# Rotary products taken from the PSUM bank, and a cast moved to ScalarE, in a transformer block

**Profiler page.** One profiled execution on the slowest core, in us unless ns is written; L12 is line 12 of the kernel. 1 busy time (PEld: TensorE's weight loads), 2 busy tenths in 40 slices (PEclk: granted clock), 3 DMA queues, 4 the chain that ended last, 5 costly groups with the idle time before them and its releaser, 6 DMA issues.

```text
span 410.2 us, 5836 instructions; the slowest of 8 cores (405.6 to 410.2 us)
## 1 busy us (share of the span) xinstructions
PE 390.2 (95%) x1960; PEld 291.2 (71%) x1960; DVE 243.3 (59%) x461; ACT 241.4 (59%) x527; POOL 141.8 (35%) x144
## 2 busy tenths in 40 slices
PE   1989979989999999999999999999999999999996
PEld 1568568645687657676554888888888888888885
DVE  3698978997988888878889574662301311111013
ACT  1355868898999999899976384574442122222220
POOL 3133975563779185830654400030314000000000
PEclk9999989998999999999999999999999999999999
DMA  7997555343251525264634580000000110000002
GB/s 204 304 298 241 146 138 118 82 112 83 62 123 41 141 66 119 50 136 130 185 127 141 194 245 12 0 0 2 1 2 0 42 62 0 0 2 0 0 2 103
DMA packets 21290, 38.08 MB, mean 93 GB/s; under 512 B 3960, under 2 KB 7546, under 8 KB 20428
## 3 DMA queue, kind: packets, MB, share of 16 engines
q1 hardware_dynamic: 18060, 31.41, 28.8%
q10 hardware_dynamic: 3200, 6.29, 4.7%
HBM read 23.50 MB, written 2.17 MB: 63 GB/s over the span
## 4 chain that ended last, share of the span: by engine, by line
PE 84%; DVE 6%; DMA 3%; issue 2%; POOL 1%; SPq 1%; ACT 1%; ACTq 0%; DVEq 0%; POOLq 0%
PE banks L970 21%; PE banks L977 21%; PE banks L380 9%; PE banks L456 7%; PE banks L472 6%; PE banks L487 6%; PE banks L404 5%; PE banks L392 5%; DMA x_res<-in_x 2%; DVE h_b L1586 1%; DVE h_t_lo L1404 1%; DMA q_stack<-q_stack 1%; PE banks L357 1%; PE banks L507 1%; POOL h_t_lo L1932 1%
## 5 line engine op out<-in xcount | busy, mean ns | idle before, releaser
L1474 DVE TENSOR_REDUCE neg_max<-banks 128x1 f32<-128x512 f32 x128 | 83.6, 682 | 17.4 <-PE banks L456 16.5
L1829 DVE TENSOR_TENSOR act_t_lo<-act,act_t_hi 128x512 fp32r<-128x512 f32 x32 | 22.6, 705 | 113.8 <-ACT act_t_hi L1319 113.8
L1065 ACT ACTIVATE banks<-banks,neg_max 128x512 f32<-128x512 f32 x128 | 85.2, 668 | 6.3 <-DVE neg_max L1474 5.8
L1058 ACT ACTIVATE probs<-banks 128x512 f32<-128x512 f32 x128 | 71.1, 601 | 14.4 <-PE banks L472 12.2
L1311 ACT ACTIVATE act<-banks,vecs 128x512 f32<-128x512 f32 x32 | 22.0, 688 | 97.7 <-PE banks L970 93.1
L456 PE MATMUL banks<-k_stack,q_stack 97*128 97x512 f32 x128 | 49.4, 417 | 3.4 <-issue 2.4
L970 PE MATMUL banks<-h_t_hi,w_hi 128*128 128x512 f32 x128 | 50.3, 393 | 0.5 <-POOL h_t_lo L1932 0.5
L970 PE MATMUL banks<-h_t_hi,w_lo 128*128 128x512 f32 x128 | 49.9, 390 | 0.0
L970 PE MATMUL banks<-h_t_lo,w_hi 128*128 128x512 f32 x128 | 49.8, 389 | 0.0
L977 PE MATMUL banks<-w_hi,act_t_lo 128*128 128x512 f32 x128 | 49.8, 389 | 0.0
L977 PE MATMUL banks<-w_hi,act_t_hi 128*128 128x512 f32 x128 | 49.8, 389 | 0.0
(11 more groups left out here) (147 smaller groups left out, 708.5 us busy)
## 6 DMA issues: line engine op xcount, KB each, us to landing
ada<-in_ada_w SPq DMA_DIRECT2D x4, 1024.0 KB, 11.2
w<-in_ff_w ACTq DMA_DIRECT2D x4, 1024.0 KB, 6.8
o<-recip_scratch SPq DMA_DIRECT2D x32, 64.0 KB, 2.1
w<-in_ff_w SPq DMA_DIRECT2D x2, 1024.0 KB, 8.5
out<-x_res SPq DMA_DIRECT2D x8, 256.0 KB, 2.1
q_stack<-part_hi SPq DMA_DIRECT2D x28, 64.0 KB, 2.0
k_stack<-part_hi SPq DMA_DIRECT2D x28, 64.0 KB, 2.0
q_stack<-q_stack SPq DMA_DIRECT2D x7, 256.0 KB, 3.1
```

Source lines behind the costliest of these rows:

```text
L1058: nc.scalar.activation(probs(u, s)[:, hh, :], second_bank(u, i)[0][:], ACT.Exp).then_inc(exp_done, 1)
L1065: nc.scalar.activation(first[i % 3][:], first[i % 3][:], ACT.Exp, bias=neg_max[:, half, i:i + 1], accum_out=sums[:, half, i:i + 1]).then_i ...
L1474: nc.vector.tensor_reduce(neg_max[:, half, i:i + 1], first[i % 3][:], AX_X, ALU.max, negate=True).then_inc(max_done, 1)
L1829: nc.vector.tensor_tensor(act_t[1][:, j % RING, :], act32[:, j % 2, :], f32(act_t[0][:, j % RING, :]), ALU.subtract).then_inc(act_lo_done, 1)
```

**Starting point.**

- Median of 3 runs: 412.02 us (411.5 to 413.26)
- Profiled execution, first to last instruction of its slowest core: 410.2 us
- Spans of the 8 cores in it: 405.6 to 410.2 us
- TensorE (PE) busy: 390.2 us, 95%
- VectorE (DVE) busy: 243.3 us, 59%
- ScalarE (ACT) busy: 241.4 us, 59%
- GpSimd (POOL) busy: 141.8 us, 35%
- TensorE's share of the chain that ended last: 84%
- TensorE idle in 50 to 60 us, in 60 to 80 us, in 110 to 140 us: 2.54, 0.40 and 0.00 us
- VectorE and ScalarE busy in 110 to 140 us: 25.0 and 28.5 us

**Reference program.**

```python
h = ada_norm(x, cond, ln1_g, ln1_b, ada1_w, ada1_b)
q = split_heads(h @ wq + bq)
k = split_heads(h @ wk + bk)
v = split_heads(h @ wv + bv)
# rotary, on pairs of neighbouring columns (xe even, xo odd):
#   re = xe * cos - xo * sin;  ro = xo * cos + xe * sin
q, k = rotary(q), rotary(k)
attn = softmax(where(mask, q @ k.T / sqrt(32), -inf))
x = x + merge_heads(attn @ v) @ wo + bo
h = ada_norm(x, cond, ln2_g, ln2_b, ada2_w, ada2_b)
return x + gelu(h @ ff_w1 + ff_b1) @ ff_w2 + ff_b2
```

**Change tried.** In units 1 to 3 VectorE used to read a projected tile from PSUM once (adding the bias, and scaling the queries), then shuffled the neighbours of the copy and multiplied that by the sine, while GpSimd multiplied the copy by the cosine and added. Now VectorE shuffles straight from PSUM, multiplies (bank + bias) by the cosine straight from PSUM, and multiplies (shuffled + bias of the neighbour) by the sine; GpSimd only adds. The scale of the queries is spread over the two tables, as its square root. All three instructions stand together in `rotate_bank`, at places in VectorE's program shown in the diff. In unit 0, tile 0 goes the same way on VectorE; ScalarE no longer copies it, and casts the four rotated tiles to their high parts, which VectorE did before. VectorE shuffles tile 1 before it computes the low part of tile 0, and rotates tile 2 before the low part of tile 1.

```diff
--- before.py
+++ after.py
@@ -49,7 +49,7 @@
 
 VECS, VEC_COLS = {}, 0
 for _name, _cols in (("ada1_b", 2 * KC), ("ada2_b", 2 * KC), ("ln1_g", KC), ("ln1_b", KC), ("ln2_g", KC), ("ln2_b", KC),
-                     ("bq", KC), ("bk", KC), ("bv", KC), ("ff_b1", NF), ("cond", KC * B)):
+                     ("bq", KC), ("bk", KC), ("bq_pairs", KC), ("bk_pairs", KC), ("bv", KC), ("ff_b1", NF), ("cond", KC * B)):
     VECS[_name] = slice(VEC_COLS, VEC_COLS + _cols)
     VEC_COLS += _cols
 
@@ -199,7 +199,7 @@
         row_in = [sem(f"row_in{i}") for i in range(2)]
         w_in = {(w, i): sem(f"{w}_in{i}") for w in ("wq", "wk", "wv") for i in range(2)} | {("wo", 0): sem("wo_in")}
         w_hi_done, w_lo_done = sem("w_hi_done"), sem("w_lo_done")
-        const_set, cond_set, bq_scaled = sem("const_set"), sem("cond_set"), sem("bq_scaled")
+        const_set, cond_set = sem("const_set"), sem("cond_set")
         ada_done, ada_copied, ada_t_done = sem("ada_done"), sem("ada_copied"), sem("ada_t_done")
         ada_sum_done, gain_done, scaled_bias_done, norm_ready = sem("ada_sum_done"), sem("gain_done"), sem("scaled_bias_done"), sem("norm_ready")
         rows_in = [sem(f"rows_in{i}") for i in range(2)]
@@ -1074,11 +1074,15 @@
                 if n == 1 and j < 2:
                     for arrived in start_stacked:
                         act.wait_ge(arrived, STACKED_START)
-                if n == j == 0:
-                    act.wait_ge(bq_scaled, 1)
+                if n == 0 and j == 1:
+                    act.wait_ge(raw_done, 1)
                 name, m = "bq" if j % 2 == 0 else "bk", 2 * half + j // 2
-                nc.scalar.activation(raw_tile(n, j), qk_bank(n, j)[:], ACT.Identity, scale=SCALE if j % 2 == 0 else 1.0,
-                                     bias=column(name, m)).then_inc(raw_done, 1)
+                nc.scalar.activation(raw_tile(n, j), qk_bank(n, j)[:], ACT.Identity, bias=column(name, m)).then_inc(raw_done, 1)
+
+            def hi_qk(j):
+
+                act.wait_ge(rot_done, j + 1)
+                nc.scalar.activation(part_tile(0, j), raw_tile(0, j), ACT.Copy).then_inc(part_hi_done, 1)
 
             def o_hi(u, half, g):
                 act.wait_ge(o_done, 2 * u + g + 1)
@@ -1130,18 +1134,22 @@
                 norm_start(2)
                 norm_start(3)
                 weight_half_hi('wv', 0)
-                raw_qk(0, 0, 0)
                 raw_qk(0, 0, 1)
                 weight_half_hi('wq', 1)
+                hi_qk(0)
+                raw_qk(0, 0, 2)
                 weight_half_hi('wk', 1)
-                raw_qk(0, 0, 2)
+                hi_qk(1)
                 raw_qk(0, 0, 3)
                 put(0, 0)
                 put(1, 0)
                 put(0, 1)
                 sums_of_exps(0, 0, 0, 1)
                 put(1, 1)
-                sums_of_exps(0, 0, 2, 3, 4, 5, 6, 7, 8)
+                hi_qk(2)
+                sums_of_exps(0, 0, 2, 3, 4, 5, 6, 7)
+                hi_qk(3)
+                sums_of_exps(0, 0, 8)
                 copy_conditioned(1, 0)
                 sums_of_exps(0, 0, 9, 10, 11, 12)
                 weight_half_hi('wv', 1)
@@ -1403,52 +1411,60 @@
                 dve.wait_ge(h_hi_done, c + 1)
                 nc.vector.tensor_tensor(h_t[1][:, c, :], h32_start[:, c, :], f32(h_t[0][:, c, :]), ALU.subtract).then_inc(h_lo_done, 1)
 
-            def raw_qk(n, half, j):
+            def rotate_bank(n, half, j):
 
                 dve.wait_ge(qk_done, 4 * n + j + 1)
-                dve.wait_ge(q_stacked if j % 2 == 0 else k_stacked, STACKED * ((4 * n + j) // 2))
+                if n > 0:
+                    dve.wait_ge(rot_done, 4 * n + j)
+                    dve.wait_ge(q_stacked if j % 2 == 0 else k_stacked, STACKED * ((4 * n + j) // 2))
+                else:
+                    dve.wait_ge(consts_in, 32)
                 if n == 1 and j < 2:
                     for arrived in start_stacked:
                         dve.wait_ge(arrived, STACKED_START)
                 if n == 1 and j == 0:
                     dve.wait_ge(raw_done, 4)
                 name, m = "bq" if j % 2 == 0 else "bk", 2 * half + j // 2
-                if j % 2 == 0:
-                    nc.vector.tensor_scalar(raw_tile(n, j), qk_bank(n, j)[:], SCALE, column(name, m), ALU.mult, ALU.add).then_inc(raw_done, 1)
+                tile, bank = swapped_tile(n, j), qk_bank(n, j)[:]
+                nc.vector.stream_shuffle(tile, bank, SWAP).then_inc(swap_done, 1)
+                nc.vector.scalar_tensor_tensor(raw_tile(n, j), bank, column(name, m), cos[:], ALU.add, ALU.mult).then_inc(raw_done, 1)
+                dve.wait_ge(swap_done, 4 * n + j + 1)
+                nc.vector.scalar_tensor_tensor(tile, tile, column(f"{name}_pairs", m), sin[:], ALU.add, ALU.mult).then_inc(sin_done, 1)
+
+            def rotate(n, j):
+
+                shuffled(j)
+                sine_part(j)
+
+            def shuffled(j):
+
+                dve.wait_ge(consts_in, 32)
+                dve.wait_ge(raw_done, j + 1)
+                nc.vector.stream_shuffle(swapped_tile(0, j), raw_tile(0, j), SWAP).then_inc(swap_done, 1)
+
+            def sine_part(j):
+
+                tile = swapped_tile(0, j)
+                dve.wait_ge(swap_done, j + 1)
+                nc.vector.tensor_tensor(tile, tile, sin[:], ALU.mult).then_inc(sin_done, 1)
+
+            def rotated_start(j):
+
+                tile = raw[:, j % 2, :]
+                if j > 0:
+                    dve.wait_ge(swap_done, j + 1)
+                    nc.vector.tensor_tensor(tile, tile, cos[:], ALU.mult).then_inc(cos_done, 1)
+                    dve.wait_ge(cos_done, j)
                 else:
-                    nc.vector.tensor_scalar(raw_tile(n, j), qk_bank(n, j)[:], column(name, m), None, ALU.add).then_inc(raw_done, 1)
-
-            def rotate(n, j):
-
-                if n > 0:
-                    dve.wait_ge(rot_done, 4 * n + j)
-                else:
-                    dve.wait_ge(consts_in, 32)
-                dve.wait_ge(raw_done, 4 * n + j + 1)
-                tile = swapped_tile(n, j)
-                nc.vector.stream_shuffle(tile, raw_tile(n, j), SWAP).then_inc(swap_done, 1)
-                dve.wait_ge(swap_done, 4 * n + j + 1)
-                nc.vector.tensor_tensor(tile, tile, sin[:], ALU.mult).then_inc(sin_done, 1)
-
-            def hi_qk(n, j):
-                dve.wait_ge(rot_done, 4 * n + j + 1)
-                if n > 0:
-
-                    dve.wait_ge(q_stacked if j % 2 == 0 else k_stacked, STACKED * (2 * n + j // 2))
-                nc.vector.tensor_copy(part_tile(n, j), raw_tile(n, j)).then_inc(part_hi_done, 1)
-
-            def rotated_start(j):
-
-                tile = raw[:, j % 2, :]
-                dve.wait_ge(swap_done, j + 1)
-                nc.vector.tensor_tensor(tile, tile, cos[:], ALU.mult).then_inc(cos_done, 1)
-                dve.wait_ge(cos_done, j + 1)
+                    dve.wait_ge(raw_done, 1)
                 dve.wait_ge(sin_done, j + 1)
                 nc.vector.tensor_tensor(tile, tile, swapped_tile(0, j), ALU.add).then_inc(rot_done, 1)
-                hi_qk(0, j)
+
+            def lo_start_qk(j):
+
                 dve.wait_ge(part_hi_done, j + 1)
                 dve.wait_ge(h_lo_done, KC)
-                nc.vector.tensor_tensor(lo_start[:, j, :], tile, f32(part_hi[:, j, :]), ALU.subtract).then_inc(part_lo_done, 1)
+                nc.vector.tensor_tensor(lo_start[:, j, :], raw_tile(0, j), f32(part_hi[:, j, :]), ALU.subtract).then_inc(part_lo_done, 1)
 
             def v_copy(n, half, t):
                 dve.wait_ge(v_done, TT * n + t + 1)
@@ -1608,7 +1624,6 @@
                 dve.wait_ge(vecs_in, 16)
                 dve.wait_ge(cond_set, 1)
                 nc.vector.tensor_copy(cond[:, :, 0:B], vecs[:, VECS['cond']].rearrange('p (c b) -> p c b', b=B)).then_inc(cond_set, 1)
-                nc.vector.tensor_scalar(vecs[:, VECS['bq']], vecs[:, VECS['bq']], SCALE, None, ALU.mult).then_inc(bq_scaled, 1)
                 norm_stats(0, 0)
                 norm_stats(0, 1)
                 normed(0, 0)
@@ -1629,32 +1644,31 @@
                 split_start(3)
                 norm_stats(1, 0)
                 norm_stats(1, 1)
-                rotate(0, 0)
+                rotate_bank(0, 0, 0)
                 rotated_start(0)
-                rotate(0, 1)
+                shuffled(1)
+                lo_start_qk(0)
+                sine_part(1)
                 rotated_start(1)
                 rotate(0, 2)
+                lo_start_qk(1)
                 maxima(0, 0, 0, 1)
                 normed(1, 0)
-                hi_qk(0, 2)
                 maxima(0, 0, 2)
                 rotate(0, 3)
                 maxima(0, 0, 3, 4, 5, 6, 7, 8)
-                hi_qk(0, 3)
                 maxima(0, 0, 9, 10)
                 normed(1, 1)
                 maxima(0, 0, 11, 12, 13)
                 norm_out(1, 0)
                 maxima(0, 0, 14, 15)
-                raw_qk(1, 1, 0)
```

(49 more changed lines are left out.)

**After the run.** Slower: a run takes 1.2% more time than it did.

The changed kernel took 417.84 us (median of 4 runs, 416.04 to 420.02), the kernel before 412.64 us in the runs beside it (median of 4). The ratio is 1.012 with a 95% interval of 1.0076 to 1.0164: about 5 us slower. The prediction was 412.8 us, with 416.0 us as its upper end. In this document a ratio compares fast runs alone, while a median given beside it is of all runs, and those of 412.97, 412.18, 414.37 and 418.59 us have one or two runs of the chip's slower state among them.

The account below looks back on a forecast made before the run. The prediction took TensorE to bound the kernel and summed 412.0 + 0.8 (opening) + 1.0 (held banks, joined passes) - 1.0 (earlier rotated tiles) = 412.8 us, with a range of 409.4 to 416.0 us.

Parts of the forecast that it names:

- The opening: Start of the kernel through unit 0: a new bank stall and a later SyncE queue, about +0.8 us.
- a new stall of nearly 0.9 us: Opening: VectorE's shuffle and cosine product release bank 0 at about 29.97 us; TensorE began to overwrite it at 29.11.
- the low part of tile 1 at 37.4 instead of 36.61 us: Opening: cast and tile 2's passes delay this low part's end, so SyncE's copies into the stacks start 0.8 us later.
- The queue's wait at the opening's end: TensorE's 2.43 us wait before the second four heads' first scores, hanging on SyncE's copies; claimed not to be shortened.
- the first term: Units 1 to 3: banks held for two passes and three passes of 2.2 us together between maxima, counted +1 us.
- a few tenths at some of the 12 places: Units 1 to 3: possible cost per place of held banks and joined passes where TensorE never idled; counted +1 us.
- The second term: All units: rotated tiles reach the stacks up to 1.8 us earlier, counted -1 us.

**Why the prediction was wrong.**

**The main cause.** In units 1 to 3 VectorE now works straight from PSUM, and that gives TensorE two waits that it did not have. The bank of a projected tile is held for two passes instead of one: TensorE's waits for the pass that frees a bank rose from 0.05 to 1.72 us (median over the eight cores, from 58.6 us on). And the shuffle from PSUM cannot begin before GpSimd has added the tile before, because both use one buffer: about 1.0 us at the start of unit 2's scores. With the change in units 1 to 3 alone the kernel took 416.65 us against 412.97 (ratio 1.0074), the larger part of the 1.012 that was measured for the whole change. With the old opening, VectorE's old order and a second buffer, so that the second pass over the bank is the main thing left of the change, it took 413.5 us against 412.18 (1.0045, interval 1.0017 to 1.0073).

**How the loss builds up.** Three mechanisms, in the order of their size:
- *A bank held for two passes.* By the times of the kernel before, TensorE waited for the second pass over a bank at 59 us (0.48 to 0.96 us on five of the eight cores), at 72.5 us (0.26 us), at 101 us (0.55 us), at 138 us (up to 0.59 us), and 0.11 and 0.22 us at two other places. In the kernel before all such waits together were at most 0.36 us on a core. With one pass and VectorE's new order TensorE lost nothing at 101 and 138 us, and with two passes and the old order it lost 0.6 and 0.3 us there; so these two steps are the second pass and not the order.
- *One shared buffer.* Two rotations stand almost in a row before unit 2's scores, and the second shuffle must wait for GpSimd's addition of the first: VectorE stood 0.95 us, ScalarE 1.22 us, and TensorE lost 1.02 us. With a second buffer that step vanished (0.06 us), although the three passes of 2.2 us still stood ahead of the same maxima.
- *Late maxima.* VectorE's rotation was made one block of three passes, and maxima wait behind it. Ahead of unit 0's second four heads it moved the first maximum from 0.82 to 2.07 us behind its score matmul; near 62 us that cost TensorE 0.3 to 0.7 us on three of the eight cores and nothing on the others. Near 121 us late maxima cost 0.2 us on every core. Neither cost is there with VectorE's old order.

**What the order alone can do.** With nothing but VectorE's old instructions moved to the new places the kernel took 418.59 us against 412.97 (1.0128), as much as the whole change. But GpSimd still had a cosine product of 1.79 us ahead of its addition there, VectorE stood 1.3 us before a shuffle until both were done, and two sine products took 1.63 and 1.24 us instead of 0.69 beside GpSimd. In the changed kernel that product is gone. With the new work in VectorE's old order the kernel took 415.63 us (1.0055) against 416.65 (1.0074) in the new order, intervals that overlap, and 0.46 us apart in the traces.

**The opening.** The prediction gave it +0.8 us: a new stall of nearly 0.9 us because bank 0 is freed by VectorE's second pass instead of ScalarE's copy, and the low part of tile 1 at 37.4 instead of 36.61 us. With the new opening alone the kernel took 414.37 us against 412.97, ratio 1.0029, so the size is right within the interval, but by luck, as the parts are not. The stall was 0.42 us on the slowest core and 0.11 us in the median of the eight. And the low part of tile 1 started no later than before, counted from the first projection (12.67 us against 12.75, medians), but took 1.78 us instead of 0.69 on every core, because GpSimd's cosine product ran beside it. Low part and scores came 1.0 us late for that reason, which was not in the sum.

**The queue's wait at the opening's end.** It was forecast to stay, as the queue starts later by as much as the scores; on the slowest cores it was 2.20 us instead of 2.43. This step held there; over the eight cores the wait is 1.77 us instead of 2.18 in the median, with 0.2 us on two cores, and TensorE now stood about 0.35 us for a held bank just ahead of it.

**Units 1 to 3.** The step that failed is "+1 us for the blocks and held banks, -1 us for rotated tiles that reach the stacks earlier", which put units 1 to 3 at nothing; with the change there alone they cost about 3 us. The mechanisms of the first term were named, and "a few tenths at some of the 12 places" fits the single waits, but the sum was mis-sized: the held banks came to 1.7 us and the blocks to 0.2 us, with 0.3 to 0.7 us more on three cores. The second term gave nothing. The first key copies of unit 1 did come earlier, at 65.23 us instead of 66.57 on the same core, but TensorE had no wait there to give back, and those of the next key tile already came 2.5 us later (64.4 against 61.9 us from the first projection, medians). And the wait for the shared buffer, about 1.0 us, was left out of the sum; the diff shows it as a wait on rot_done ahead of the shuffle from PSUM, and the kernel before had placed maxima between those two rotations.

**What the forecast should have weighed.** TensorE had 0.00 us of idle time from 110 to 140 us, with ScalarE busy 28.5 of 30 us. After the change the profile has 0.69 us of idle there and ScalarE at 26.55 us. In the windows view of the kernel after (window, PE, PEld, DVE, ACT, POOL busy with counts, clock, DMA share, GB/s):

```profile
80.00:110.00 30.00, 27.72 (x147) 17.34 (x140) 26.49 (x59) 26.77 (x66) 13.61 (x13) 0.94 0.32 77
110.00:140.00 30.00, 29.31 (x159) 20.71 (x158) 23.99 (x46) 26.55 (x70) 14.43 (x13) 1.00 0.38 89
```

In such a stretch TensorE has no wait of its own that a new one could hide in, so a bank freed one pass later shows in the time. The three score banks do give some slack for a late maximum: three passes of 2.2 us ahead of three waiting maxima cost 0.06 us with the second buffer, and 1.02 us with VectorE's 0.95 us of waiting in front of them.

**What stays open.** The share of each of the 12 places was not tried one by one. No kernel was run that takes only the second pass out of the changed one, so its 1.7 us are read from TensorE's waits. The parts, 0.74 us for the opening at 58.6 us, 1.7 us for held banks, 1.0 us for the buffer and 0.2 us for late maxima, make 3.7 of the 4.67 us by which TensorE is late at the end. Four more stretches of 3.4 us at the lower clock stand in the eight cores after than before (11 against 7). At 1.2 us each, an estimate from the 381.0 and 382.2 us above, that is 0.6 us for a core on average; whether the new waits brought them is not shown, and neither is the rest.

**What to carry to other kernels.**

Where TensorE never idles, the time for which a PSUM bank is held is on the critical path, though VectorE is only 58% busy: a second pass of 0.73 us over each bank cost TensorE mostly 0.1 to 0.6 us at each of six places, 1.7 us in all. When a new producer starts to write a buffer that another engine still reads, count the wait at each place too, in the trace, and not as an average. Before work is taken from an engine, look for a wait that it ends; 22 us off GpSimd ended none of TensorE's. And the order of VectorE's program is worth as much as its work: moving old instructions, with none added, cost 1.3%, and waits for GpSimd that the old order had avoided were part of it.

**What the runs showed of the hardware.**

A VectorE product or subtraction of two SBUF tiles can be stopped by a GpSimd instruction that runs beside it. In the new opening the low part of tile 1 is issued into GpSimd's cosine product (timeline after, core 5, VectorE and GpSimd):

```profile
34.54 0.69 DVE L1449 TENSOR_TENSOR swapped_later<-swapped_later,sin 128x512 f32<-128x512 f32 x1
35.15 1.78 DVE L1467 TENSOR_TENSOR lo_start<-raw,part_hi 128x512 fp32r<-128x512 f32 x1
...
34.59 1.80 POOL L1879 TENSOR_TENSOR raw_start<-raw_start,cos 128x512 f32<-128x512 f32 x1 [5.39 <-DVE swapped_later L1443]
36.46 1.62 POOL L1884 TENSOR_TENSOR raw_start<-raw_start,swapped_later 128x512 f32<-128x512 f32 x1
```

The product that began 0.05 us before GpSimd's took its usual 0.69 us; the subtraction that came while GpSimd was at work ended at 36.93 us, 0.54 us after GpSimd's product, and took 1.78 us, on all eight cores between 1.77 and 1.78. GpSimd's next addition, begun while VectorE was at it, took 1.62 us instead of its mean of 1.28. The kernel before has the same once on two of its eight cores: the low part of h at 24.01 us took 2.87 us instead of 0.69 beside GpSimd's split of a weight (timeline before, core 4, VectorE and GpSimd):

```profile
24.01 2.87 DVE L1404 TENSOR_TENSOR h_t_lo<-h_start,h_t_hi 128x512 fp32r<-128x512 f32 x1
...
23.94 2.38 POOL L1949 TENSOR_TENSOR wv_lo<-wv,wv_hi 128x1024 fp32r<-128x1024 f32 x1 [8.38 <-ACT wv_hi L1028]
```

The Trainium skill, "SBUF — State Buffer", in the section "SBUF: two separate sides", says that VectorE and GpSimd share a pair of ports as an exclusive lock: a VectorE operation with two SBUF inputs and a GpSimd operation that reads SBUF exclude each other for a whole instruction, and whichever starts first has it. These rows agree, with 1.78 and 2.87 us against 0.69, and with GpSimd's 1.62 us against 1.28 where VectorE was first.
